# Shorter contractions in three matmuls of a cross-attention and mixture-of-experts kernel

## The chip, the cores and the metric

The kernel runs on one core of one Trainium2 chip. The metric is device time in microseconds (us); the time given for a kernel is the median of its runs.

## The reference

Input: x [8, 256, 512], a context [8, 256, 512], a mask over the 256 context rows of each batch, two gates, and the weights of a router and of eight experts (gate and up 192x512, down 512x192). All values are fp32.

```python
x = x + tanh(g_xattn) * attn(layernorm(x), ctx, mask)
x = x + tanh(g_ffn) * moe(layernorm(x))
# attn: softmax(q @ ctx.T / sqrt(512), masked columns at -1e30) @ ctx, 0 for a batch whose mask is empty
# moe:  probs = softmax(xt @ w_router.T); the two best of 8 experts, weights renormalized
#       out += weight * (silu(xt @ w_gate.T) * (xt @ w_up.T)) @ w_down.T
```

## The kernel before

**Two stages.** In the first (attention and routing, up to some 140 us) the 2048 rows of x are worked on as 16 tiles of 128 rows, two to a batch, in a software pipeline: a loop over steps `s` in which every engine handles several tiles at different depths. In the second (experts, from some 147 us on) each of NT = 39 tiles holds 128 rows that belong to one expert; the rows are gathered from HBM by an indirect DMA and the result is added into the output by another one. A tile's expert number is read into a register, so that the weights are addressed through it. Each engine's program is written out by hand, with semaphores between the engines, and TensorE executes its instructions in the order in which the code issues them.

**Attention on TensorE**, for each tile `k`: `t1` transposes the normalized tile (line 884), `tp` transposes the softmax weights (890), `score` computes the scores of tile k, `pv` the weighted sum (913), `t2` (921) and `rt` (932) the router's logits. `score` begins with one bf16 matmul (line 900) that writes the mask's bias: its stationary operand is one column of an 8x8 identity, repeated to 128 columns, and its moving operand is `mb`, [128, 256], in which only the first 8 of the 128 rows are not zero. Eight fp32 matmul passes follow into the same bank (line 902).

**Routing on TensorE**: once for each of the 8 batches `cum` (line 935) counts, with sums over rows, which slot each row takes. For each of two halves it issues matmuls with a moving operand of 8 columns. The second of them (line 945) adds 2048 * e in column e: all 128 rows of the constant `ebr` hold 16 * e, and the stationary operand is all ones, so the contraction sums 128 equal rows.

**Experts on TensorE**, for each tile `j` (the loop at line 1069): `gu` (twelve matmuls of 384 columns, lines 1036, 1037, 1040), then `tx` of the next tile (four transposes, 1026), then `down` of the tile before (five matmuls of 512 columns, 1059 to 1064), then `th` (two transposes of the activations, 1049). Products are in a split form, value = high + low, with operands of the kind fp32r. The 192 activations of an expert make two chunks. The second chunk (columns 128 to 255 of `H`) holds the last 64 activations twice; `WD2` holds in its rows 0 to 63 the matching weights and in rows 64 to 127 the low parts of these weights. So the matmul of line 1061, over 128 rows, gives high*high and high*low at once, and that of line 1064 gives low*high (rows 0 to 63) and low*low (rows 64 to 127).

**VectorE** clears `mb` once at the start (line 570) and later writes its first 8 rows (line 782). Lines 978 and 1006, which the change does not touch, are the two places at which a matmul of the kernel does not use the whole 128x128 array: 978 (stationary 8 rows x 64 columns) and 1006 (128 rows x 1 column). Line 900's `idb`, line 945's `ebr` and `onesb` are parts of one constant tile, `CB`.

Of the kernel before, what the change touches and what calls it, by code (L numbers as in the profile page):

```python
# [5 lines left out]
B, S, D = 8, 256, 512  # L6
# [21 lines left out]
def flamingo(nc, x, ctxn, ctxt, mask, gates, wr, wgu, wd1, wd2, cst, cstb, out):  # L28
    fp32 = mybir.dt.float32
    f32r = mybir.dt.float32r  # L30
    bf16 = mybir.dt.bfloat16
# [8 lines left out]
    with ctx:  # L40
        def sb(name, shape, dt=fp32, where=None):
            return (where or ctx).enter_context(nc.sbuf_tensor(name, shape, dt))
# [4 lines left out]
        def sem(name):  # L47
            return ctx.enter_context(nc.semaphore(name))
# [6 lines left out]
        WD2 = sb("WD2", [128, E, D], f32r)  # L55
# [19 lines left out]
        CB = sb("CB", [128, 272], bf16)  # L75
        tri = CB[:, 0:128]
        onesb = CB[:, 128:256]
        idb = CB[:, 256:264]
        ebr = CB[:, 264:272]
        WR = sb("WR", [128, KC, E])  # L80
        rs1 = sb("rs1", [128, 16])
        rs2 = sb("rs2", [128, 16])
# [19 lines left out]
        a = ExitStack()  # L102
# [12 lines left out]
        Z = Y2[:].rearrange("p i d -> p (i d)")[:, 0:DW]  # L115
        mrow = sb("mrow", [B, S], mybir.dt.uint8, where=a)
        mbf = P[0:B, 0, :]
        mb = sb("mb", [128, S], bf16, where=a)
        gr = sb("gr", [B, 2], where=a)
        gt = sb("gt", [B, 2], where=a)  # L120
        va = sb("va", [B, 1], where=a)
# [34 lines left out]
        HTl = sb("HTl", [128, 2, 2, 128], f32r, where=b_)  # L156
# [7 lines left out]
        SC = [S0, S1]  # L164
# [19 lines left out]
        s_mb = sem("s_mb")  # L184
# [160 lines left out]
        def _(pool):  # L345
# [15 lines left out]
            def lo(u):  # L361
                pool.wait_ge(s_wh, u + 1)
                _, raw, hi, low = wunit(u)
                half = part(u)[1] == 4
                p = slice(64, 128) if half else slice(0, 128)
                if half:
                    settle()
                pool.tensor_tensor(out=low, in0=raw[p], in1=hi[p].bitcast(fp32), op=ALU.subtract).then_inc(s_wl, 1)  # L368
                last[0] = (s_wl, u + 1)
                if half:  # L370
                    settle()
# [187 lines left out]
        def _(dve):  # L559
            chain = [0]  # L560

            def link(ins):

                chain[0] += 1
                ins.then_inc(s_d, 1)
                dve.wait_ge(s_d, chain[0])

            dve.memset(MS[:, :, :, :], 0.0).then_inc(s_ms0, 1)
            dve.memset(Rn[:, 0, :], 0.0).then_inc(s_rn, 1)
            dve.memset(mb[:, :], 0.0)  # L570
            link(dve.memset(gv[:, :], 0.0))

            def mark(ins):
# [205 lines left out]
            for _ in nbias(mv1, rs1, nb1, 0, s_rs1, s_nb1):  # L779
                pass  # L780
            link(dve.tensor_reduce(va[:, :], mrow[:, :], AX.X, ALU.max))
            dve.tensor_scalar(mb[0:B, :], mbf, va[:, 0:1], None, ALU.mult).then_inc(s_mb, 1)
            dve.wait_ge(s_gt, 1)
            link(dve.tensor_scalar(gv[:, 0:8], ident[0:B, 0:B], va[:, 0:1], gt[:, 0:1], ALU.mult, ALU.mult))
            dve.tensor_scalar(gv[:, 8:9], ident[0:B, 0:1], gt[:, 1:2], None, ALU.mult).then_inc(s_gv, 1)
# [87 lines left out]
        def _(pe):  # L873
# [20 lines left out]
            def score(k):  # L894
                b = k // 2
                pe.wait_ge(s_xt, k + 1)
                pe.wait_ge(s_ct[b % 2], 16 * (b // 2 + 1))
                if k >= 2:
                    pe.wait_ge(s_pt, k - 1)
                pe.matmul(SC[k % 2][:, 0:S], idb[:, b:b + 1].to_broadcast([128, 128]), mb[:, :], start=True, stop=False)  # L900
                for c in range(KC):
                    m = pe.matmul(SC[k % 2][:, 0:S], XLT[:, k % 2, c, :], CT[:, b % 2, c, :],  # L902
                                  start=False, stop=(c == KC - 1))
                m.then_inc(s_sc, 1)
# [30 lines left out]
            def cum(b):  # L935
                pe.wait_ge(s_ms, b + 1)
                if b:
                    pe.wait_ge(s_cr, b)
                else:
                    pe.wait_ge(s_gbc, 1)  # L940
                pe.wait_ge(s_rn, min(b, RB) + 1)
                for i in range(2):
                    o = PC[:, 8 * i:8 * i + 8]
                    pe.matmul(o, tri, MS[:, b, i, :], start=True, stop=False)
                    pe.matmul(o, onesb, ebr, start=False, stop=False)
                    for t in range(2 * RB, 2 * b) if b > RB else ():
                        pe.matmul(o, onesb, MS[:, t // 2, t % 2, :], start=False, stop=False)
                    if i:
                        pe.matmul(o, onesb, MS[:, b, 0, :], start=False, stop=False)
                    m = pe.matmul(o, onesb, Rn[:, min(b, RB), :], start=False, stop=True)  # L950
                m.then_inc(s_cum, 1)
# [11 lines left out]
            for s in range(STEPS):  # L963
# [9 lines left out]
                if 0 <= s - 1 < NTK:  # L973
                    score(s - 1)
# [13 lines left out]
                if s == NTK + 3:  # L988
                    cum((s - 7) // 2)
# [4 lines left out]
                if s >= 7 and s % 2 == 1 and (s - 7) // 2 < B and s != NTK + 3:  # L994
                    cum((s - 7) // 2)
# [22 lines left out]
            def expert(j):  # L1018
                return pe.value_load(ER[0:1, j:j + 1], min_val=0, max_val=E - 1)
# [32 lines left out]
            def down(j, e):  # L1052
                o = (PO, PL)[j % 2][:, :]
                if j >= 2:
                    pe.wait_ge(s_y, j - 1)
                elif j == 1:
                    pe.wait_ge(s_ej, 1)
                pe.wait_ge(s_hh, j + 1)
                pe.matmul(o, HTh[:, j % 2, 0, :], WD1h[:, bass.ds(e, 1), :], start=True, stop=False)  # L1059
                pe.matmul(o, HTh[:, j % 2, 0, :], WD1l[:, bass.ds(e, 1), :], start=False, stop=False)  # L1060
                pe.matmul(o, HTh[:, j % 2, 1, :], WD2[:, bass.ds(e, 1), :], start=False, stop=False)  # L1061
                pe.wait_ge(s_hl, j + 1)
                pe.matmul(o, HTl[:, j % 2, 0, :], WD1h[:, bass.ds(e, 1), :], start=False, stop=False)  # L1063
                pe.matmul(o, HTl[:, j % 2, 1, :], WD2[:, bass.ds(e, 1), :], start=False, stop=True)\  # L1064
                    .then_inc(s_dn, 1)

            tx(0)
            prev, e = None, expert(0)
            for j in range(NT + 1):
                if j == NTK:  # L1070

                    pe.wait_ge(s_wl, NU)
                if j < NT:
                    gu(j, e)
                    nxt = expert(j + 1) if j + 1 < NT else None
                if j + 1 < NT:
                    tx(j + 1)
                if j >= 1:
                    down(j - 1, prev)
                if j < NT:  # L1080
                    th(j)
                    prev, e = e, nxt
# [63 lines left out]
```

## Time and profile before

| | us |
|---|---|
| median of 3 runs | 316.43 |
| lowest and highest run | 315.73, 319.20 |
| the profiled execution, its own time | 319.20 |
| its span in the profile | 317.4 |
| TensorE busy in it (matmuls) | 271.6 |
| TensorE busy with weight loads | 230.1 |
| VectorE, GpSimd, ScalarE busy | 177.1, 169.6, 152.6 |

The profile is of one execution, the slowest of the three. The span runs from its first to its last instruction; 1.8 us of its time lie around it. PE is TensorE's matmuls, PEld its weight loads (LDWEIGHTS), which can run beside matmuls; DVE is VectorE, ACT ScalarE, POOL GpSimd, SP the engine that issues the plain DMAs. L12 is line 12 of the kernel. The end of a matmul in the trace is modelled, its start is recorded. PEclk is the granted clock of TensorE as a share of 2.4 GHz.

### The profile page before, as it was taken

The page shows a single profiled execution, that of the slowest core. Times are in us where ns is not written, and L with a number is a line of the kernel's source. Part 1 is how long each engine was busy: PE and PEld are TensorE (multiplying, and loading weights), DVE is VectorE, ACT ScalarE, POOL GpSimd, SP SyncE. Part 2 cuts the span into 40 slices and gives each one's busy share as a digit, 9 for nine tenths or more (in the row PEclk, how much of TensorE's full clock was granted, in tenths as well). Part 3 has the DMA queues.
Part 4 walks back from the last instruction along what each step waited for, and adds up shares of the span by engine and source line. Part 5 has one row for each costly group of instructions (what it writes and reads, how often), then busy time and mean ns, then how long its engine had stood idle before and what let it go on. Part 6 is the DMA issues. An engine that isn't in the chain of part 4 may idle for free.

```text
span 317.4 us, 5721 instructions
## 1 busy us (share of the span) xinstructions
PE 271.6 (86%) x1566; PEld 230.1 (72%) x1566; DVE 177.1 (56%) x664; ACT 152.6 (48%) x321; POOL 169.6 (53%) x155
## 2 busy tenths in 40 slices
PE   1975999999789978467999999999999999999910
PEld 1743876776658747356899999999999999999810
DVE  4462676999676889960444444444444444444400
ACT  3525866855568546200455554444444444444410
POOL 1224464665445537416157686838757486666250
PEclk9996999999999996555999999999999999999975
DMA  7996878788689536306067675866959688596670
GB/s 218 366 406 250 297 270 273 243 312 285 212 280 388 201 97 179 93 1 186 17 99 138 110 141 111 145 131 113 163 106 168 123 143 163 106 167 105 89 94 5
DMA packets 27821, 55.50 MB, mean 175 GB/s; under 512 B 5456, under 2 KB 5584, under 8 KB 27792
## 3 DMA queue, kind: packets, MB, share of 16 engines
q0 software_dynamic: 8736, 20.61, 36.1%
q1 hardware_dynamic: 19056, 34.53, 31.5%
q8 instruction: 15, 0.25, 0.4%
q14 instruction: 14, 0.11, 0.1%
HBM read 33.81 MB, written 21.32 MB: 174 GB/s over the span
## 4 chain that ended last, share of the span: by engine, by line
PE 53%; DMA 17%; DVE 10%; SPq 9%; issue 5%; ACT 2%; POOL 1%; ACTq 0%; POOLq 0%; DVEq 0%
DMA out<-X 11%; PE S L1036 9%; PE S L1040 9%; PE S L1037 9%; PE A L1026 5%; DMA x2s<-Y 4%; DMA WGl<-in_wgu 3%; SPq L293 3%; DVE TB L695 2%; SPq L275 2%; PE PO L913 2%; PE PO L1059 2%; PE PO L1064 1%; PE PO L1063 1%; PE PO L1061 1%
## 5 line engine op out<-in xcount | busy, mean ns | idle before, releaser
L422 POOL DMA_INDIRECT out<-YT,IXI x39 | 61.8, 1585 | 48.4 <-ACT YT L541 20.4
L1036 PE MATMUL S<-WGh,XTh 128*128 x156 | 56.7, 363 | 0.8 <-ACT XTh L520 0.8
L1037 PE MATMUL S<-WGl,XTh 128*128 x156 | 53.1, 340 | 0.0
L399 POOL DMA_INDIRECT XG<-x2s,IXI x39 | 38.4, 985 | 18.3 <-issue 8.5
L846 DVE TENSOR_TENSOR H<-SG,S 128x192 f32<-128x192 f32 x39 | 13.8, 354 | 51.9 <-ACT SG L527 48.2
L368 POOL TENSOR_TENSOR WGl<-WGl,WGh 128x512 fp32r<-128x512 f32 x24 | 30.6, 1278 | 22.1 <-ACT WGh L484 22.0
L527 ACT ACTIVATE SG<-S 128x192 f32<-128x192 f32 x39 | 12.9, 331 | 54.2 <-PE S L1040 47.5
L913 PE MATMUL PO<-CX,PT 128*128 128x512 f32 x64 | 33.2, 642 | 6.7 <-ACT PT L455 5.4
L359 POOL TENSOR_TENSOR rs<-mv,CS 128x1 f32<-128x1 f32 x32 | 17.7, 553 | 32.4 <-DVE mv L589 32.4
L839 DVE TENSOR_TENSOR XTl<-A,XTh 128x512 fp32r<-128x512 f32 x39 | 27.0, 692 | 14.0 <-ACT XTh L520 13.5
L1040 PE MATMUL S<-WGh,XTl 128*128 x156 | 34.1, 341 | 0.0
L1036 PEld LDWEIGHTS S<-WGh,XTh 128*128 128x128 f32 x156 | 29.8, 191 | 1.6 <-issue 1.5
L902 PE MATMUL S<-CT,XLT 128*128 128x256 f32 x128 | 30.6, 382 | 0.0
L1037 PEld LDWEIGHTS S<-WGl,XTh 128*128 128x128 f32 x156 | 30.0, 192 | 0.0
L1040 PEld LDWEIGHTS S<-WGh,XTl 128*128 128x128 f32 x156 | 28.3, 191 | 0.0
L520 ACT ACTIVATE XTh<-A 128x512 fp32r<-128x512 f32 x39 | 23.4, 599 | 9.3 <-issue 5.0
L479 ACT ACTIVATE Y<-X,nb,rs 128x512 f32<-128x512 f32 x16 | 13.0, 813 | 28.8 <-DVE nb L598 19.0
L583 DVE BATCH_NORM_STATS2 st<-X 128x6 f32<-128x512 f32 x32 | 22.1, 691 | 5.9 <-DMA X<-in_x 5.3
L902 PEld LDWEIGHTS S<-CT,XLT 128*128 128x128 f32 x128 | 23.4, 193 | 2.7
L1026 PE MATMUL A<-CS,XG 128*128 128x128 f32 x156 | 24.1, 278 | 1.3 <-DMA XG<-x2s,IXI 1.3
L913 PEld LDWEIGHTS PO<-CX,PT 128*128 128x128 f32 x64 | 11.5, 199 | 16.0 <-issue 8.2
L1026 PEld LDWEIGHTS A<-CS,XG 128*128 128x128 f32 x156 | 20.0, 144 | 2.9 <-issue 1.5
(151 smaller groups left out, 560.2 us busy)
## 6 DMA issues: line engine op xcount, KB each, us to landing
WGl<-in_wgu SPq DMA_DIRECT2D x24, 256.0 KB, 5.4
X<-in_x SPq DMA_DIRECT2D x16, 256.0 KB, 4.0
CT<-in_ctxt SPq DMA_DIRECT2D x8, 512.0 KB, 6.1
CX<-in_ctxn SPq DMA_DIRECT2D x8, 512.0 KB, 5.7
out<-X SPq DMA_DIRECT2D x16, 256.0 KB, 4.8
x2s<-Y SPq DMA_DIRECT2D x16, 256.0 KB, 4.8
WD1l<-in_wd SPq DMA_DIRECT2D x8, 256.0 KB, 4.7
WS<-in_wd SPq DMA_DIRECT2D x8, 256.0 KB, 4.6
```

Source lines behind the costliest of these rows:

```text
L368: pool.tensor_tensor(out=low, in0=raw[p], in1=hi[p].bitcast(fp32), op=ALU.subtract).then_inc(s_wl, 1)
L399: pool.indirect_dma_start(out=XG[:, j % NX, :], out_offset=None, in_=x2s, in_offset=bass.IndirectOffsetOnAxis(ap=IXI[:, j:j + 1], axis=0))\
L422: pool.indirect_dma_start(out=out, out_offset=bass.IndirectOffsetOnAxis(ap=IXI[:, j:j + 1], axis=0), in_=YT[:, j % NB, :], in_offset=None, ...
L520: act.activation(XTh[:, j % 2, :, :], (A0, A1)[j % 2][:, :].rearrange("p (k c) -> p k c", k=KC), ACT.Copy).then_inc(s_xh, 1)
L583: n = mark(dve.bn_stats(st[:, k % 2, :], src))
L839: dve.tensor_tensor(XTl[:, j % 2, :, :], (A0, A1)[j % 2][:, :].rearrange("p (k c) -> p k c", k=KC), XTh[:, j % 2, :, :].bitcast(fp32), ALU ...
L902: m = pe.matmul(SC[k % 2][:, 0:S], XLT[:, k % 2, c, :], CT[:, b % 2, c, :], start=False, stop=(c == KC - 1))
L913: m = pe.matmul(PO[:, :], PT[:, k % 2, c, :], CX[:, b % 2, c, :], start=(c == 0), stop=(c == 1))
L1026: m = pe.transpose((A0, A1)[j % 2][:, 128 * c:128 * c + 128], XG[:, j % NX, 128 * c:128 * c + 128], ident)
L1036: pe.matmul(o, XTh[:, j % 2, c, :], WGh[:, bass.ds(e, 1), c, :], start=(c == 0), stop=False)
L1037: pe.matmul(o, XTh[:, j % 2, c, :], WGl[:, bass.ds(e, 1), c, :], start=False, stop=False)
L1040: m = pe.matmul(o, XTl[:, j % 2, c, :], WGh[:, bass.ds(e, 1), c, :], start=False, stop=(c == KC - 1))
```

## The change

Three matmuls contract over fewer rows. The mask's bias (line 900) over 8 rows instead of 128; the rows of `mb` beyond 8, and their clearing at line 570, go. The constant of the slots (line 945) over 1 row, which now holds 2048 * e, instead of 128 rows of 16 * e. The last matmul of `down` (line 1064) over rows 0 to 63, so that the product low*low of the second chunk is no longer added. Numbers of instructions on TensorE, their columns, their order and their waits stay.

```diff
-        idb = CB[:, 256:264]
-        ebr = CB[:, 264:272]
+        idb = CB[0:B, 256:264]
+        ebr = CB[0:1, 264:272]
...
-        mb = sb("mb", [128, S], bf16, where=a)
+        mb = sb("mb", [B, S], bf16, where=a)
...
-            dve.memset(mb[:, :], 0.0)
...
-            dve.tensor_scalar(mb[0:B, :], mbf, va[:, 0:1], None, ALU.mult).then_inc(s_mb, 1)
+            dve.tensor_scalar(mb[:, :], mbf, va[:, 0:1], None, ALU.mult).then_inc(s_mb, 1)
...
-                pe.matmul(SC[k % 2][:, 0:S], idb[:, b:b + 1].to_broadcast([128, 128]), mb[:, :], start=True, stop=False)
+                pe.matmul(SC[k % 2][:, 0:S], idb[:, b:b + 1].to_broadcast([B, 128]), mb[:, :], start=True, stop=False)
...
-                    pe.matmul(o, onesb, ebr, start=False, stop=False)
+                    pe.matmul(o, onesb[0:1, :], ebr, start=False, stop=False)
...
-                pe.matmul(o, HTl[:, j % 2, 1, :], WD2[:, bass.ds(e, 1), :], start=False, stop=True)\
+                pe.matmul(o, HTl[0:64, j % 2, 1, :], WD2[0:64, bass.ds(e, 1), :], start=False, stop=True)\
...
-    cb[:, 264:272] = np.arange(8) * 16
+    cb[0, 264:272] = np.arange(8) * 2048
```

## Rows read from the trace of the kernel before

**Rows 1.** The page's part 2: granted TensorE clock in 40 slices of the span.

```profile
PEclk9996999999999996555999999999999999999975
```

**Rows 2.** Busy time by windows (us from the span's start; TensorE only).

```profile
core 0: us, PE busy (x), PEclk, DMA share, GB/s
156.00:303.00 147.00, 145.97 (x855) 1.00 0.70 125
...
36.00:110.00 74.00, 68.76 (x408) 1.00 0.80 279
```

**Rows 3.** The chain that ended last: start us, us, what; two stretches.

```profile
82.88 4.96 DMA out<-X
...
293.74 0.24 PE PL L1064
293.98 0.22 PE PC L1049 x2
```

**Rows 4.** The three matmuls by line: count, duration ns min/median/max.

```profile
L1064 PE MATMUL PO<-WD,HTl x20: 392/396/400, 156.4 to 303.6; 128*128 x20
...
L900 PE MATMUL S<-mb,CB x16: 272/273/396, 10.9 to 108.8; 128*128 128x256 bf16 x16
...
L945 PE MATMUL PC<-CB x16: 166/166/168, 55.4 to 133.8; 128*128 128x8 bf16 x16
```

**Rows 5.** Timeline of one expert tile, matmuls: start us, us, engine, line, operation.

```profile
202.42 0.48 PE L1059 MATMUL PO<-WD1h,HTh 128*128 x1
...
203.20 0.39 PE L1063 MATMUL PO<-WD1h,HTl 128*128 x1
203.44 0.39 PE L1064 MATMUL PO<-WD,HTl 128*128 x1
203.66 0.38 PE L1049 MATMUL PTB<-CS,H 128*128 128x128 f32 x2
```

**Rows 6.** The same tile, weight loads.

```profile
202.39 0.19 PEld L1059 LDWEIGHTS PO<-WD1h,HTh 128*128 128x128 f32 x1
...
203.44 0.37 PEld L1049 LDWEIGHTS PTB<-CS,H 128*128 128x128 f32 x2
```

**Rows 7.** Timeline around line 978 (8 rows x 64 columns), and VectorE's line 785.

```profile
12.93 0.38 PE L902 MATMUL S<-CT,XLT 128*128 128x256 f32 x1
13.24 0.14 PEld L978 LDWEIGHTS PC<-gv,CS 8*64 8x64 f32 x2 [0.33 <-issue]
...
L785 DVE TENSOR_SCALAR gv<-CS,gt x1: 201/201/201, 6.6 to 6.6; 8x1 f32<-8x1 f32 x1
```

**Rows 8.** Timeline after lines 1001 (whole array) and 1006 (128 rows x 1 column).

```profile
134.00 0.17 PE L1001 MATMUL PL<-Rn,CB 128*128 128x8 bf16 x1
134.00 0.29 PEld L956 LDWEIGHTS PTB<-TB,TA 128*128 128x128 f32 x1
...
137.95 0.29 PE L1006 MATMUL PO<-sel,CS 128*1 128x40 f32 x2 [2.16 <-DVE sel L741]
138.17 0.29 PEld L956 LDWEIGHTS PTB<-TB,TA 128*128 128x128 f32 x1
```

**Rows 9.** Timeline of `score` of one tile and of one matmul of `cum`.

```profile
62.02 0.38 PE L890 MATMUL S<-CS,P 128*128 128x128 f32 x2
...
62.24 0.27 PE L900 MATMUL S<-mb,CB 128*128 128x256 bf16 x1
...
62.35 0.38 PE L902 MATMUL S<-CT,XLT 128*128 128x256 f32 x1
...
67.51 0.17 PE L945 MATMUL PC<-CB 128*128 128x8 bf16 x1
```

**Rows 10.** VectorE at the start.

```profile
0.91 0.17 DVE L570 MEMSET mb<- 128x128 uint32 x1
...
3.55 0.69 DVE L583 BATCH_NORM_STATS2 st<-X 128x6 f32<-128x512 f32 x1 [2.47 <-DMA X<-in_x]
```

**Rows 11.** The chain in the first expert tile, at the lower clock.

```profile
148.16 0.32 PE S L1036
```

## The prediction, made before the changed kernel was run

> **What bounds the kernel now.** I read four views, in this order. The clock line of the page first [rows 1]: the experts' stage runs at the full 2.4 GHz, and the low stretch lies between the stages. Then the busy time by windows [rows 2]: between 156 and 303 us TensorE is busy for 145.97 of 147 us, so this stage is TensorE's; between 36 and 110 us it is busy for 68.76 of 74 us, and 5.24 us are idle. Then the chain that ended last [rows 3]: in the experts' stage it steps from matmul to matmul (L1064, then L1049, 0.24 and 0.22 us), in the attention stage it steps over the store of X (4.96 us) and other DMAs. So a tenth of a us more on TensorE in each of the 39 expert tiles is paid in full, and one more in an attention tile is paid only in part. Last, the timeline of one expert tile, matmuls and loads side by side [rows 5, 6].
>
> **What the change removes.** Nothing that can be seen in time. The three matmuls [rows 4] keep their columns, and a matmul's place in the stream goes by its columns: L1063 to L1064, 512 columns, 0.24 us; L900 to L902, 256 columns, 0.11 us; L945, 8 columns. The one removed instruction, the clearing of mb, takes 0.17 us and is followed by 2.47 us in which VectorE waits for the first tile of x [rows 10]: worth nothing. If the load of X were faster by these 2.47 us, its 0.17 us would show once. A shorter load of the 64-row stationary operand would also be worth nothing, since the loads lie under the matmul ahead of them [rows 5, 6]: the load for L1049 starts at 203.44, exactly when L1064 starts, and its matmul starts at 203.66.
>
> **What it adds.** Each of the three matmuls now stands as a matmul on part of the rows between matmuls on the whole array. Twice for each of them TensorE goes over from one shape of the array to another. The kernel before has that at two places, and at both the load that follows does not run beside the matmul ahead of it.
> First place, L978, 8 rows x 64 columns [rows 7]. Its data were ready at 6.8 us (L785), yet its load starts at 13.24 us, 0.31 us after the start of the L902 matmul ahead, with 0.33 us idle that no engine is named for. The modelled end of L902 is 12.93 + 0.38 = 13.31, so the load begins 0.07 us before it.
> Second place, from L1006 back to the whole array [rows 8]. Two matmuls end, modelled, at 137.95 + 0.29 = 138.24; the load of L956 starts at 138.17, again 0.07 us before that end. The same load after a whole-array matmul (L1001) starts at 134.00, at the matmul's own start.
> So I read a rule from the rows: after a change of shape the next load starts 0.07 us before the modelled end of the matmul ahead, not at its start. What these rows leave open is that in both the columns change, while the change here alters only the rows; no row of this trace has a change in rows alone.
>
> In sentences by themselves, what the notes say. The Trainium skill, "TensorEngine Tiling (Array Packing)", Key Properties, holds that changing the tiling mode, not merely the tile, drains TensorE, and lists 64-row and 32-row modes at full width as modes of their own; by it row-only changes cost as computed below, and the two places of this trace agree with it (the load 0.31 us after the start of L902, and 0.07 us before the modelled end in both). The Trainium skill, "TensorE: Matmul & The Clock Gate", Why this matters for your kernels, says that a single matmul with a contraction of 32 takes as long as one of 128; by that alone the time would stay at 316.4, and it is the first rival below. No run here shows it yet.
>
> **The price in an expert tile.** How long after its load does a matmul get going when the load is not hidden? L1059 shows it [rows 5, 6]: load at 202.39, matmul recorded at 202.42 but 0.48 us long where the others of 512 columns take 0.39; so it really begins at 202.42 + 0.09 = 202.51, 0.12 us after its load.
> Into the short shape: L1063 starts at 203.20 and ends at 203.59; the load of L1064 starts at 203.52, the matmul gets going at 203.64 instead of 203.44: +0.20 us.
> Out of it: L1064 then ends at 203.64 + 0.39 = 204.03, the load of L1049 starts at 203.96, its first transpose at 204.08 instead of 203.66: +0.42 us in all for the tile.
> 39 tiles x 0.42 = 16.4 us, all of it on the path. Bounds: zero if a change of rows alone needs no emptying; above, if the load waits for the full modelled end and the matmul for the whole 0.19 us load: 0.39 + 0.19 - 0.24 = 0.34 in and 0.39 + 0.19 - 0.22 = 0.36 out, 0.70 a tile, 27.3 us. I take 0.42, as the two places agree to 0.01 us on the 0.07.
>
> **The price in the attention stage.** score [rows 9]: the transposes L890 end at 62.40, the load for L900 starts at 62.33 instead of under them; a bf16 load of 98 ns I let cost 0.05 us, about half of the 0.12 above. L900 gets going at 62.38 instead of 62.24: +0.14. It ends at 62.65, the load of L902 starts at 62.58, its matmul at 62.70 instead of 62.35: +0.35 for a tile, x16 = 5.6 us. cum: each L945 takes 0.17 us in the trace but 0.03 us of the stream; into it and out of it the load now comes 0.10 us after the start of a matmul and 0.04 us more pass before the next, 0.14 instead of 0.03: 0.11 twice, 0.22 for each of 16 matmuls, 3.5 us. Together 9.1 us of TensorE's own time. Cover: 5.24 us idle between 36 and 110 us, and a chain that there runs over DMAs of some 5 us each [rows 2, 3]. Bounds: zero (all covered) and 9.1. I take half, 4.6 us, since TensorE is 93% busy in that window (68.76 of 74) and the chain is not on it. If the DMAs were faster, all 9.1 would count.
>
> **Sum.** 16.4 + 4.6 = 21.0 us. The profiled execution took 319.2 us (span 317.4 and 1.8 around it), so it would take 340.2; it is 2.8 us above the median of the runs shown, 316.4, and against that the forecast is 337.4 us. With both upper bounds: 316.4 + 36.4 = 352.8.
>
> **Rivals.**
> 1. No emptying for a change in rows alone: the load of L1064 still starts with L1063, at 203.20. For it speaks that both places in the trace change the columns as well. Against it, that L1006 has all 128 rows and L978 only 8, so quite different partial shapes behave alike. Time: 316.4, within 0.5. This is the side on which the kernel is not slower; it turns on one thing, whether the load after a row-only change overlaps.
> 2. The chopped stream lets the clock fall. At the lower level a 384-column matmul takes 0.32 us [rows 11] and at the upper an estimated 0.17 (between the 0.11 of 256 columns and the 0.24 of 512): 12 of them are 1.8 us more a tile. If a quarter of the 39 tiles ran so, 10 x 1.8 = 18 us come on top: 355 us. For it: a tile would be stretched from 3.95 us (147 us for 855 matmuls, 23 a tile) to 4.37, with 0.42 us in which nothing streams. Against it: between 36 and 110 us it is idle for 7% and keeps the full clock [rows 2], and here the gaps are of 0.2 us.
> 3. Fewer rows load faster: L978's loads of 64 columns and 8 rows take 0.14 us for two that overlap, against 0.19 for one of 128x128 [rows 6, 7]. If 0.06 us came off in every tile, 39 x 0.06 = 2.3 us, 314.1 us. Against it, a load is hidden today, so nothing of it can come off the stream.
>
> **How the numbers follow.** Emptying at every change, at whatever share of the price: 0.78 (forecast, 337.4; its own range 324 to 350, from half of the price up to near the upper bounds). No emptying: 0.16. Clock falls as well: 0.03. Faster loads that show: 0.03, of which 0.01 beyond 1% and the rest within it. About 1% (3.2 us) is what a measurement of this kernel can tell from no change. The first and the third case are slower by more than that: 0.81, of which I give 0.01 to a mere few tenths of the price, so 0.80. Within 1%: 0.16 + 0.02 + 0.01 = 0.19. Faster: 0.01. The range is 321 to 350: it holds the forecast's case nearly whole, with a third of the price as its lower end, and leaves out the no-emptying case and the clock's.
>
> **What would show it.** In the timeline of an expert tile, the load of L1064 at some 0.32 us after the start of L1063 rather than 0.00, that of L1049 likewise after L1064, idle time on PEld that names no releaser, and a tile of some 4.4 instead of 3.95 us; the same around L900 and L945. The durations of L1064, L900 and L945 as before, to 0.01 us. The granted clock still 1.00 from 156 to 303 us. The stage between 36 and 110 us longer by less than TensorE's own 9.1 us. I am wrong if the load of L1064 still starts with L1063 (then there is no change at all), or if the attention stage absorbs nothing or all of its share.

## The result, and the profile after

| | us |
|---|---|
| the kernel before, median of 4 runs | 317.81 (315.73 to 319.59) |
| the changed kernel, median of 4 runs | 330.12 (329.04 to 331.40) |
| ratio, changed to before | 1.039, 95% interval 1.031 to 1.048 |
| the changed kernel's profiled execution | 330.51, span 328.7 |

The kernel is 12.3 us slower; 21.0 were forecast, in a range of 321 to 350. Executions more than 1.5% above the fastest of their kernel count as slow: the ratios and their intervals leave them out, the medians do not. In the code of the changed kernel every line behind the removed clearing has a number lower by one: L1063 is what was L1064, L899 was L900, L944 was L945.

The clock line of the page, against [rows 1]: after its first tiles the experts' stage runs at the full clock as before, so the interrupted stream of matmuls did not cost the clock.

```profile
PEclk9996999999999975578999999999999999999985
```

Busy time by windows, TensorE only, against [rows 2]. The experts' stage is still TensorE's alone; in the attention stage TensorE is now busy for 72.27 of 74 us, 3.5 more than before.

```profile
36.00:110.00 74.00, 72.27 (x407) 1.00 0.81 274
...
170.00:313.00 143.00, 142.70 (x769) 1.00 0.67 119
```

The chain that ended last, in an expert tile, against [rows 3]. L1063 holds the chain for 0.42 us where it was 0.24, and the transposes for 0.37 where they were 0.22.

```profile
154.82 0.42 PE PO L1063
155.24 0.37 PE PTB L1048 x2
```

The last matmul of down by line, loads and matmuls, against [rows 4]. "64*128" is its shape; of 512 columns it is recorded 0.10 us longer than before, since its load is no longer hidden. Ahead of the 39 loads lie 14.3 us of idle time (on PEld) with no releaser, so the trace names no other engine that TensorE waited for.

```profile
L1063 PEld LDWEIGHTS PO<-WD,HTl x20: 182/183/183, 154.7 to 314.7; 64*128 64x128 f32 x20
L1063 PE MATMUL PO<-WD,HTl x20: 492/492/498, 154.7 to 314.7; 64*128 x20
...
  issue: 14.3, 39
```

The timeline of one tile, matmuls and then loads, against [rows 5, 6]. Read the load of L1063: the matmul ahead (L1062) starts at 209.78 and ends, modelled, at 209.78 + 0.39 = 210.17; the load starts at 210.10, 0.07 before that end. The load of L1048: 210.10 + 0.49 = 210.59, the load at 210.52, 0.07 before the end again. From one tile's last down matmul to the next one's 4.26 us pass (210.10 to 214.36), before it were 3.92.

```profile
209.78 0.39 PE L1062 MATMUL PL<-WD1h,HTl 128*128 x1
210.10 0.49 PE L1063 MATMUL PL<-WD,HTl 64*128 x1
210.52 0.44 PE L1048 MATMUL PC<-CS,H 128*128 128x128 f32 x2
210.72 0.42 PE L1035 MATMUL S<-WGh,XTh 128*128 x1
...
214.36 0.49 PE L1063 MATMUL PO<-WD,HTl 64*128 x1
```

```profile
210.10 0.18 PEld L1063 LDWEIGHTS PL<-WD,HTl 64*128 64x128 f32 x1 [0.36 <-issue]
210.52 0.20 PEld L1048 LDWEIGHTS PC<-CS,H 128*128 128x128 f32 x2 [0.24 <-issue]
```

The attention stage, score and one cum, against [rows 9]. In the kernel before:

```profile
62.35 1.89 PE L902 MATMUL S<-CT,XLT 128*128 128x256 f32 x8
64.08 0.95 PE L932 MATMUL PL<-WR,Y2T 128*128 128x8 f32 x8
...
67.48 0.17 PE L944 MATMUL PC<-MS,CB 128*128 128x8 bf16 x1
...
67.66 0.64 PE L956 MATMUL PTB<-TB,TA 128*128 128x128 f32 x4
```

In the changed kernel:

```profile
61.89 1.99 PE L901 MATMUL S<-CT,XLT 128*128 128x256 f32 x8
63.72 0.95 PE L931 MATMUL PL<-WR,Y2T 128*128 128x8 f32 x8
...
66.77 0.17 PE L943 MATMUL PC<-MS,CB 128*128 128x8 bf16 x1
66.87 0.17 PE L944 MATMUL PC<-CB 1*128 1x8 bf16 x1
...
67.29 0.64 PE L955 MATMUL PTB<-TB,TA 128*128 128x128 f32 x4
...
68.22 0.38 PE L889 MATMUL S<-CS,P 128*128 128x128 f32 x2
68.54 0.28 PE L899 MATMUL S<-mb,CB 8*128 8x256 bf16 x1
68.75 1.56 PE L901 MATMUL S<-CT,XLT 128*128 128x256 f32 x6
```

From the transposes (L889) to the first product (L901) 0.53 us pass, before it were 0.33. The first product is itself 0.10 us late behind its recorded start: from the start of the products to that of the router's matmuls (L931) it is 1.83 us instead of 1.73. So score takes 0.30 us more in a tile. A whole cum, from L943 to L955, takes 0.52 us instead of 0.18, 0.34 more. Over 16 tiles and 8 cums that is 4.7 + 2.7 = 7.4 us of TensorE's stream.

**Where the time went.** The rows by line date the experts' stage, from its first matmul (L1036) to the last start of L1064 [rows 4]. In the kernel before:

```profile
L1036 PE MATMUL S<-WGh,XTh x156: 333/338/681, 147.2 to 299.0; 128*128 x156
```

In the changed kernel:

```profile
L1035 PE MATMUL S<-WGh,XTh x156: 333/338/522, 146.1 to 309.8; 128*128 x156
```

The stage begins at 146.1 instead of 147.2 us and its last down matmul starts at 314.7 instead of 303.6: 168.6 instead of 156.4 us. All of the loss is in it (+12.2); the attention stage in front came out 1.1 us shorter, in spite of its longer stream on TensorE, and 1.1 us is less than what its length varies by from kernel to kernel (143.0 to 147.5 us, see experiments 10 and 11).

### The profile page after: what moved, and what is told of

The parts are those of the page before. It is cut to its first block, busy times and chain, and to the rows that moved or that the text cites. A ratio compares the mean times of both kernels' runs of the same rounds, so it can differ in the third digit from the quotient of the medians.

```text
span 328.7 us, 5720 instructions
## 1 busy us (share of the span) xinstructions
PE 289.5 (88%) x1566; PEld 229.0 (70%) x1566; DVE 178.5 (54%) x663; ACT 152.8 (46%) x321; POOL 169.2 (51%) x155
## 4 chain that ended last, share of the span: by engine, by line
PE 59%; DVE 13%; DMA 11%; SPq 5%; issue 4%; ACT 3%; POOL 1%; ACTq 0%; POOLq 0%; DVEq 0%
PE S L1035 9%; PE S L1039 8%; PE S L1036 8%; PE A L1025 5%; DMA out<-X 4%; DMA x2s<-Y 3%; PE PO L912 3%; DMA WGl<-in_wgu 3%; PE PO L1063 3%; PE PL L1063 2%; PE PTB L1048 2%; PE PC L1048 2%; DVE TB L694 2%; PE S L901 2%; DVE X L628 2%
## 5 line engine op out<-in xcount | busy, mean ns | idle before, releaser
L1035 PE MATMUL S<-WGh,XTh 128*128 x156 | 56.0, 359 | 1.0 <-ACT XTh L520 1.0
L1036 PE MATMUL S<-WGl,XTh 128*128 x156 | 52.7, 338 | 0.0
L901 PE MATMUL S<-CT,XLT 128*128 128x256 f32 x128 | 31.9, 392 | 0.0
L1035 PEld LDWEIGHTS S<-WGh,XTh 128*128 128x128 f32 x156 | 29.4, 189 | 1.4 <-issue 1.4
L1036 PEld LDWEIGHTS S<-WGl,XTh 128*128 128x128 f32 x156 | 29.6, 190 | 0.0
L901 PEld LDWEIGHTS S<-CT,XLT 128*128 128x128 f32 x128 | 23.0, 189 | 4.4
L1025 PE MATMUL A<-CS,XG 128*128 128x128 f32 x156 | 23.8, 276 | 1.4 <-DMA XG<-x2s,IXI 1.4
L1025 PEld LDWEIGHTS A<-CS,XG 128*128 128x128 f32 x156 | 19.7, 142 | 3.0 <-issue 1.6
```

Of the source, the lines that this page charges most:

```text
L1025: m = pe.transpose((A0, A1)[j % 2][:, 128 * c:128 * c + 128], XG[:, j % NX, 128 * c:128 * c + 128], ident)
L1035: pe.matmul(o, XTh[:, j % 2, c, :], WGh[:, bass.ds(e, 1), c, :], start=(c == 0), stop=False)
L1036: pe.matmul(o, XTh[:, j % 2, c, :], WGl[:, bass.ds(e, 1), c, :], start=False, stop=False)
```

## The experiments

The theory after the result: whenever the shape of the array changes from one matmul to the next, the next load waits until the matmul ahead is nearly through; in down that is 0.34 us a tile (L1062 to L1035 0.94 us, against 0.60 before), 39 tiles, 13.3 us, all on the path; in the attention stage the same effect is hidden. The expectations below put it there at 5.9 us of TensorE's stream, from the recorded starts of the first products alone; the timelines above give 7.4. Rivals: the attention stage pays a share; rows count and not the shape; the price is per short matmul and not per change.

**1. The last matmul of down alone**

```diff
-                pe.matmul(o, HTl[:, j % 2, 1, :], WD2[:, bass.ds(e, 1), :], start=False, stop=True)\
+                pe.matmul(o, HTl[0:64, j % 2, 1, :], WD2[0:64, bass.ds(e, 1), :], start=False, stop=True)\
```

> Only the last matmul of down contracts over 64 rows. Theory (an emptying at each change of the array's shape, 0.34 us a tile as the changed kernel's timeline has it, all of it on the path): 39 x 0.34 = +13.3 us over the kernel before, ratio some 1.04, as slow as the whole change. Rival (the attention stage pays a share too): clearly less than the whole change, +7 to +10 us.

Measured: 330.03 us against 317.69, ratio 1.036 (1.028 to 1.045): +12.3 us at the medians, 8.8 to 14.2 by the interval, as much as the whole change. The upper part of what the rival expected (+7 to +10) lies inside that interval; the trace decides against it. The experts' stage takes as long as in the changed kernel, 168.7 us (145.2 to 313.9) against 168.6, and experiment 2 bounds the attention stage's share from its own side.

**2. The bias and the slots' constant alone.** The whole diff of the change but for the line above.

> Only the mask's bias and the constant of the slots are short; down is as before. Theory (the attention stage hides it): within 1 us of the kernel before, though TensorE's own stream is longer by 16 x 0.20 + 8 x 0.34 = 5.9 us. Rival (it pays): +3 to +6 us.

Measured: 318.09 us against 317.69, ratio 1.002 (0.998 to 1.006). So this part costs 0.4 us at the medians (0.7 by the ratio) and by the interval at most 2.0, and the attention stage hides most of its 7.4 us or all of it. TensorE's stream is longer all the same: in the window from 36 to 106 us it is busy for 67.83 of 70 us, where the kernel before has 65.03.

**3. The same matmul of down over 96 rows**

```diff
-                pe.matmul(o, HTl[:, j % 2, 1, :], WD2[:, bass.ds(e, 1), :], start=False, stop=True)\
+                pe.matmul(o, HTl[0:96, j % 2, 1, :], WD2[0:96, bass.ds(e, 1), :], start=False, stop=True)\
```

> The last matmul of down contracts over rows 0 to 95 (a third of the low*low rows is left out): fewer rows, but more than half of the array. Theory (the shape that the instruction takes counts, and 96 rows need the whole array): no change, within 1 us, load of the next matmul again at the start of the one ahead. Rival (any matmul on fewer than 128 rows empties the array): +13 us, as with 64.

Measured: 318.60 us against 317.69, ratio 1.004 (0.999 to 1.009). The timeline of a tile in it, matmuls and loads:

```profile
210.12 0.39 PE L1063 MATMUL PL<-WD1h,HTl 128*128 x1
210.36 0.39 PE L1064 MATMUL PL<-WD,HTl 96*128 x1
210.59 0.38 PE L1049 MATMUL PC<-CS,H 128*128 128x128 f32 x2
210.73 0.42 PE L1036 MATMUL S<-WGh,XTh 128*128 x1
```

```profile
210.13 0.19 PEld L1064 LDWEIGHTS PL<-WD,HTl 96*128 96x128 f32 x1
210.36 0.37 PEld L1049 LDWEIGHTS PC<-CS,H 128*128 128x128 f32 x2
```

The load on 96 rows starts 0.01 us after the matmul ahead, and the one behind it exactly with it; the tile takes from L1063 to L1036 0.61 us, the same as before within 0.01. So fewer rows cost nothing by themselves; between 96 and 64 rows lies a step. Where in between, these runs do not show, nor does a row say that at 96 rows the array keeps its whole shape: that is how I read the missing wait.

**4. Two short matmuls, one behind the other**

```diff
-                pe.matmul(o, HTl[:, j % 2, 0, :], WD1h[:, bass.ds(e, 1), :], start=False, stop=False)
+                pe.matmul(o, HTl[0:64, j % 2, 0, :], WD1h[0:64, bass.ds(e, 1), :], start=False, stop=False)
...
+                pe.matmul(o, HTl[0:64, j % 2, 1, :], WD2[0:64, bass.ds(e, 1), :], start=False, stop=True)\
```

> The last two matmuls of down, one behind the other, contract over 64 rows (low*high of the first chunk is then summed over 64 of its 128 rows only; that part of the result is left out). Theory (price per change of shape, and there are still two in a tile): +13.3 us, and the load of the second short matmul starts with the first one. Rival (price per short matmul): +26 us.

Measured: 328.39 us against 317.69, ratio 1.031 (1.024 to 1.039), +10.7 us: with two short matmuls no more than with one. The experts' stage takes 168.8 us in its trace, as with one short matmul. Its loads:

```profile
211.46 0.18 PEld L1063 LDWEIGHTS PL<-WD1h,HTl 64*128 64x128 f32 x1 [0.36 <-issue]
211.57 0.19 PEld L1064 LDWEIGHTS PL<-WD,HTl 64*128 64x128 f32 x1
...
212.11 0.20 PEld L1049 LDWEIGHTS PC<-CS,H 128*128 128x128 f32 x2 [0.36 <-issue]
```

The second short load is 0.11 us behind the first, with no idle time: from 64 rows to 64 rows the load does not wait for the matmul ahead. Idle time is at the two edges only, on the way in and on the way out.

**5. Two short matmuls with a whole one between them**

```diff
-                pe.matmul(o, HTh[:, j % 2, 1, :], WD2[:, bass.ds(e, 1), :], start=False, stop=False)
+                pe.matmul(o, HTh[0:64, j % 2, 1, :], WD2[0:64, bass.ds(e, 1), :], start=False, stop=False)
...
+                pe.matmul(o, HTl[0:64, j % 2, 1, :], WD2[0:64, bass.ds(e, 1), :], start=False, stop=True)\
```

> Two of the five matmuls of down are short, the third and the fifth, with one whole-array matmul between them (high*low of the second chunk is left out of the result): four changes of shape in a tile instead of two. Theory (price per change): twice the price of the down change alone, +25 to +27 us over the kernel before, some 343 us. Rival (price per tile, or only the last short matmul ahead of the transposes costs): +13 us.

Measured: 344.38 us against 315.90, ratio 1.092 (1.084 to 1.100), +28.5 us.

```profile
208.59 0.40 PE L1060 MATMUL PO<-WD1l,HTh 128*128 x1
208.92 0.49 PE L1061 MATMUL PO<-WD,HTh 64*128 x1
209.34 0.49 PE L1063 MATMUL PO<-WD1h,HTl 128*128 x1
209.77 0.49 PE L1064 MATMUL PO<-WD,HTl 64*128 x1
210.19 0.44 PE L1049 MATMUL PTB<-CS,H 128*128 128x128 f32 x2
```

L1063 starts 0.42 us after L1061 and is itself recorded at 0.49 us, though it uses the whole array: it bears the change back, as well as being the one behind which the next change waits. Three of the four changes lie ahead of a 512-column matmul (0.42 - 0.23 = 0.19 us each), the last ahead of the transposes. That is somewhat more than twice the price of two changes, and accounts for the 28.5 us where 25 to 27 were expected: 39 x (3 x 0.19 + 0.15) = 28.1.

**6 and 7. More work on TensorE in the attention stage.** score issues the bias four times, between the fp32 products; masked scores get -4e30, the others 0, so the result stays.

```diff
                 for c in range(KC):
+                    if c:
+                        pe.matmul(SC[k % 2][:, 0:S], idb[:, b:b + 1].to_broadcast([128, 128]), mb[:, :], start=False, stop=False)
```

In the second kernel the same on top of experiment 2, with `[B, 128]`.

> score issues the bias matmul four times, between the fp32 products, all over 128 rows: 3 x 0.11 = 0.33 us more of TensorE in each of 16 attention tiles, 5.3 us, with no change of shape. Theory (the attention stage has cover for some 6 us): +0 to +1.5 us. Rival (that stage is TensorE's): +5 us.

> The same four bias matmuls, over 8 rows (with the short constant of the slots as in the attention part of the change): 8 changes of shape in a tile. TensorE's stream is longer than in the kernel before by some 0.20 x 4 + 0.33 = 1.13 us a tile plus 2.7 us in cum, 21 us in all. Theory (cover of about 6 us, then TensorE becomes that stage's bound): +10 to +16 us. Rival (a change of shape costs the attention stage nothing at all): as with four over 128 rows.

Measured, four over 128 rows: 317.62 us against 318.03, ratio 0.997 (0.994 to 1.000). 5.3 us more of whole-array matmuls are hidden entirely. Four over 8 rows: 328.45 us, ratio 1.031 (1.023 to 1.040), +10.4 us. The latter's timeline and its window from 36 to 106 us, TensorE only:

```profile
64.55 0.28 PE L899 MATMUL S<-mb,CB 8*128 8x256 bf16 x1
...
65.39 0.28 PE L902 MATMUL S<-mb,CB 8*128 8x256 bf16 x1
```

```profile
36.00:106.00 70.00, 70.00 (x358) 1.00 0.77 253
```

And the first matmul of the experts' stage by line (here L1037):

```profile
L1037 PE MATMUL S<-WGh,XTh x156: 333/338/681, 156.8 to 308.8; 128*128 x156
```

TensorE is busy for all of the 70 us, and the first expert matmul comes at 156.8 us instead of 147.2. From one short bias to the next 0.84 us pass, with two products in between; over 128 rows it would be 0.11 + 0.43 = 0.54. So each short bias costs 0.30 us, and a tile 4 x 0.30 + 0.33 = 1.5 us, not the 1.13 of the expectation: the stream is some 27 us longer than in the kernel before (24 in score and 2.7 in cum), of which 10 show. The cover of this stage is finite, by these figures some 17 us, and behind it a change of shape is paid there too.

**8 and 9. Smaller stores.** To see what the cover is, the stores of X out of the attention stage are cut to 64 of 512 columns (the first residual sum is left out of the rest of the output), with long and with short bias and slot matmuls.

```diff
-                    sp.dma_start(rows(out, k), X[:, k % NXT, :]).then_inc(s_so[k % 4], 16)
+                    sp.dma_start(rows(out, k)[:, 0:64], X[:, k % NXT, 0:64]).then_inc(s_so[k % 4], 16)
```

> The attention stage's stores of X write 64 of 512 columns (the rest of the first residual sum is left out of the result), TensorE as in the kernel before. If the stage hangs on its DMAs, it gets shorter, by up to some 5 us; if on TensorE, within 1 us.

> The same small stores (same part of the result left out) with the short bias and slot matmuls. Theory (the DMAs were the cover): slower than the kernel with small stores and long matmuls by 2 to 6 us. Rival (something else hides the 5.9 us): within 1 us of it.

Measured: 315.40 us (ratio 0.987, 0.978 to 0.996) with the long ones, 316.21 us (0.993, 0.990 to 0.996) with the short ones. The smaller stores are worth 2.6 us at the medians (by the interval 1 to 7), so the stage hung on its DMAs in part. The short matmuls now cost 0.8 us at the median, where 2 to 6 were expected: the stores alone were not the cover. The chain by line, window 36 to 106 us, with long matmuls, begins so:

```profile
by line: DVE st L583 14.8%; issue 11.8%; DVE X L629 9.5%; PE PO L913 5.8%; DVE TB L695 5.6%; DVE dd L649 5.6%; PE S L902 4.9%; ACT P L448 3.5%; DVE TA L688 3.4%; DVE mv L586 3.0%; PE PL L932 2.5%; DVE nb L598 2.3%; DVE mv L589 2.1%; DVE nmx
```

The stores are gone from it and VectorE stands first, ahead of TensorE. With the small stores and the short matmuls it is TensorE that stands first:

```profile
by line: PE PO L912 22.7%; PE S L901 22.0%; PE PL L931 9.0%; PE A L920 5.3%; PE A L883 5.2%; DVE st L582 3.7%; DVE X L628 3.3%; PE S L889 2.5%; PE S L899 2.4%; issue 2.4%; PE PTB L955 2.2%; DVE TB L694 1.9%; DVE comb L713 1.6%; DVE dd L648 
```

So VectorE's chain lay close under the stores, and TensorE's, made longer, close to VectorE's.

**10 and 11. Less for VectorE too.** In addition the statistics of both layernorms are taken over 256 of 512 columns.

```diff
-                n = mark(dve.bn_stats(st[:, k % 2, :], src))
+                n = mark(dve.bn_stats(st[:, k % 2, :], src[:, 0:256]))
```

> Small stores of X (64 of 512 columns) and layernorm statistics over 256 of 512 columns (the result's layernorms and its first residual sum are then not the reference's); TensorE as in the kernel before. VectorE gets some 2 x 0.3 us a tile less to do. If VectorE bounds the attention stage once the stores are small: first expert matmul earlier than the 142.8 us of the kernel with small stores alone, by 1 to 4 us. If TensorE does: the same.

> The same light stage (same parts left out or changed) with the short bias and slot matmuls. Theory (DMAs and VectorE together were the cover, and with both made lighter TensorE is the bound): +3 to +6 us over the light kernel with long matmuls, of the 5.9 us that its stream grows by. Rival (something else hides it): within 1 us.

Measured: 311.97 us (310.65 to 313.66 in 6 runs; ratio 0.987, 0.981 to 0.993) with the long, 314.15 us (313.29 to 316.25 in 12 runs; ratio 0.992, 0.989 to 0.996) with the short matmuls: +2.2 us. In the profiled executions the first expert matmul comes at 139.5 and 143.7 us, where it came at 142.8 with small stores and long matmuls. The 2.2 us at the medians are less than the 3 to 6 us that I expected, and more than the rival's one. The chain by line of the latter, same window:

```profile
by line: PE PO L912 19.4%; PE S L901 19.2%; PE PL L931 7.9%; issue 5.9%; PE A L920 5.3%; PE A L883 5.1%; DVE X L628 4.2%; POOL rs L359 3.9%; DVE TB L694 3.5%; DVE st L582 2.4%; PE S L889 2.2%; PE PTB L955 2.2%; PE S L899 2.1%; POOL WD L368 
```

TensorE leads here as it did with the short matmuls in experiment 9; in experiment 10, with the long ones, it is first too, with 13.0 and 12.3% for its two first lines. As the covers are made smaller one by one, the price of the short matmuls in the attention stage rises at the median from 0.4 over 0.8 to 2.2 us, of the 7.4 by which the stream grows. In the first two pairs the difference is smaller than the scatter of the runs; in the third the runs of the two kernels overlap by 0.4 us only (313.29 to 313.66), though their ratios' intervals still meet. Which engine covers how much of the 7.4 us is not settled by these pairs: the stage's length varies by itself, 143.0 to 147.5 us to the first expert matmul in four kernels whose attention stage is that of the kernel before (143.0 with 96 rows, 144.9, 145.2 and 147.5 in experiments 5, 1 and 4).

## Why the prediction came out as it did

- **The mechanism in down was right**, read off two places at which another shape stood in the kernel before. The load of the short matmul starts 0.32 us after the start of the matmul ahead and 0.07 us before its modelled end, as forecast to 0.01 us, and so does the load behind it. That only the rows change made no difference (experiment 1), which the prediction had left open. That not every cut in rows costs something was not forecast; experiment 3 shows it (96 rows), and 4 and 5 show that the price is one per change and not one per short matmul. The Trainium skill, "TensorEngine Tiling (Array Packing)", Key Properties, says that changing the tiling mode, not just the tile, drains TensorE; these runs agree for 128 to 64 rows (14.3 us idle ahead of 39 loads) and show no wait between two matmuls of 64 rows (0.11 us from load to load).
- **The term "out of it" was too large.** Forecast: 0.42 us a tile, 16.4 us. The timeline: 0.34, 13.3 us. The way in costs 0.19 (forecast 0.20), the way out 0.15 (forecast 0.22). I let the transposes get going 0.12 us after their load, as L1059 does; in the changed kernel L1035 follows L1048 by 0.20 instead of 0.14 us, so the transposes lose only 0.06 after theirs. The loads of such transposes last 0.14 us in the trace (L1025: mean 142 ns) and that of L1059 0.19, so I had the 0.12 from the wrong kind of matmul; that the shorter load is the reason is not tested. The tile took 4.26 us, where some 4.4 were forecast, and L1063 is recorded at 0.49 us, where the sign named was a duration as before to 0.01 us.
- **The attention stage's term failed.** Forecast: half of 9.1 us, 4.6. Measured: 0.4 us, 0.7 by the ratio (experiment 2). By the prediction's own sign ("if the attention stage absorbs nothing or all of its share") this part was wrong, as nearly all was absorbed. Two things were off. TensorE's own stream grew by 7.4 us and not 9.1: 0.30 a tile in score (forecast 0.35, the way in 0.10 and not 0.14) and 0.34 in each cum (forecast 0.44). And "half" had no row behind it. Idle time in one window was not the measure of the cover either: 5.24 us are idle between 36 and 110 us, and experiment 7 hides some 17 us. Experiment 6 hides 5.3 us entirely.
- **The sum.** 13.3 + 0.4 = 13.7 us against 21.0 forecast; measured 12.3. In the traces the experts' stage grew by 12.2 us. Some of the 13.3 fell on time in which TensorE had been idle: 1.03 us between 156 and 303 us before [rows 2], 0.30 between 170 and 313 us now. The rest is within the scatter of the runs. Both terms of the forecast were too large, so no error hid another; the change is 0.59 of the forecast one, and the range was wide enough to hold it.
- **The rivals.** A change in rows alone that empties nothing (the first rival) is refuted by the load of L1063. The clock did not fall: 1.00 from 170 to 313 us (the second rival). The short load is faster, 0.183 against 0.187 us, and worth nothing. The removed clearing of mb cannot be seen: experiment 2 contains it and is not faster.

## What to carry to other kernels

In a dense stream of matmuls, count the changes of the array's shape and not the rows. Rows that carry zeros (or a constant spread over all of them) cost no time here: the bias is recorded at 0.273 us on 128 rows and at 0.278 on 8. A single matmul on 64 or 8 rows between full ones costs 0.15 to 0.19 us for each change, one on 1 row among matmuls of 8 columns 0.08, because the next load starts only near the end of the matmul ahead. Where short matmuls are needed, put those of the same number of rows side by side. And when a stage of several near-equal bounds is to absorb an addition, a fixed share of it is no estimate: add known work of that size to the stage and measure, as experiment 6 does.

## What the runs showed of the hardware that was not expected

A matmul on 96 rows behaves like one on 128 in the rows shown, its load included (0.19 us, started 0.01 us after the matmul ahead). And the price of a change depends on what follows: 0.19 us ahead of a matmul of 512 columns with a 0.19 us load, 0.15 ahead of the transposes and on average around the bias, and about 0.08 among the 8-column bf16 matmuls of cum (0.34 us for four changes).
